# Second and fourth attention of an eight-stage transformer stack, changed from 128-row to 64-row TensorE tiles

## The chip, the cores and the metric

The kernel runs on one core of one Trainium2 chip. The metric is device microseconds for one launch. Three timed runs of the kernel before gave 1287.77, 1286.43 and 1281.38 us, a median of 1286.43 us. All durations below come from one further, profiled execution.

## The reference

Four batch entries of 256 tokens, 128 wide, with a context of 512 tokens, pass through eight stages: attention, mixture of experts, and so on, four times. The second and fourth attention (stages `a1` and `a3`) have 16 heads of 8 dimensions, queries from the 256 tokens and keys and values from the 512 context tokens:

```
q, k, v = x_norm @ Wq, ctx @ Wk, ctx @ Wv        # 16 heads of 8
scores  = (q . k) / sqrt(8), masked to -inf       # 256 x 512 for each head
out     = softmax(scores) @ v                     # 256 x 8 for each head
x       = x + concat(out) @ Wo + bo
```

`a1` masks with one mask for all tokens of a query tile, `a3` with a mask on the context and with biases on q, k and v. The experts of stages `f0` to `f3` and the first and third attention are computed elsewhere in the kernel and keep their order.

## The kernel before, in words

One loop of two iterations handles two batch entries (`r` = 0 and 1) each time, and walks through `a0, f0, a1, f1, a2, f2, a3, f3`, each for r = 0 and then r = 1. So `a1` and `a3` are passed eight times: four passes with r = 0, four with r = 1. The program is written out by hand for each engine, with semaphores between them; nothing is scheduled by a tool, so an engine that waits holds everything behind it in its own list.

Inside one pass of `attention` (called for `a1` and `a3`) the work is cut into 32 units, one for each head and each query tile of 128 tokens. A unit goes through five steps:

- `scores(u)` on PE (L705): one 128x512 product in rounded fp32 into a PSUM bank, bank 0 for even units and bank 2 for odd ones. The 128 contracted rows hold four heads, 32 rows each, since every head's 8 dimensions stand there four times, to carry the exact value as a rounded part and a rest. `qst_m`, which POOL makes (L504), is the queries with all heads but one put to zero.
- `add_bias(u)` on DVE (L1311): reads the bank, adds the mask, writes `prob` (a ring of four slots) and the row's extreme `negmax`. PE's `scores(u)` waits for the `add_bias` two units earlier.
- `exps(u)` on ACT (L1003): the exponential, in place in `prob`.
- `turn(u)` on PE (L718): four 128x128 transposes with `ident`, three units behind the scores.
- `copy_turned(u)` out of PSUM into `probT` or `probT_more`: DVE for even units (L1320), ACT for odd ones (L1010).

After each four heads (8 units), `av_both` on PE (L740) multiplies the values with the turned weights, in four tiles of 32 columns side by side, spread over three steps; ACT copies the result out (L1018, `o_raw`), PE turns it back (`turn_out`, L725), DVE divides (`normalize`, L1327 and L1328). `begin` starts the next stage's first products (L591 for an attention), here after the last `turn_out`. At the end come `L766` (turn the heads' output) and `L770` (output projection), and DVE adds into `X` (L1365). DVE also prepares the next stage's tokens in between (`ready_spread` L1154, `ready_normed` L1163, `ready_logits` L1432 to L1453 when a mixture follows).

The first attention `a0` is already in another form: `attention_pairs` handles two units together, with scores (L622) and transposes (L635) in tiles of 64 rows; it is not touched.

Of the kernel before, what the change touches and what calls it, by code (L numbers as in the profile page):

```python
# [14 lines left out]
ALU = mybir.AluOpType  # L15
# [24 lines left out]
def build(nc, a, out):  # L40
# [12 lines left out]
    with ExitStack() as ctx:  # L53
# [28 lines left out]
        lane8 = sb("lane8", [P, 4])  # L82
# [32 lines left out]
        with nc.sbuf_tensor("keysT", [P, HALF, KV0], F32) as keysT, \  # L115
                nc.sbuf_tensor("qm", [P, HEADS, S], F32) as qm:
            pass
        kst = sb("kst", [P, 4, S2], F32R)
        qst = sb("qst", [P, 4, S], F32R)
        qst_m = sb("qst_m", [P, HEADS, S], F32R)  # L120

        probT_more = sb("probT_more", [P, HALF * KV0 - 4 * S2 - 4 * S]).ap().rearrange("p (s k q) -> p s k q", s=3, k=CT)
        vals = sb("vals", [P, 6, 1024])

        vals_pad = vals[:, 0:2, :].rearrange("p a b -> p (a b)").rearrange("p (k h r) -> p k h r", k=CT, h=HEADS)
        prob = sb("prob", [P, 4, KV0])
        probT = sb("probT", [P, 24, P])
        probT_heads = probT[:].rearrange("p (s k t) q -> p s k (t q)", s=3, k=CT)
# [37 lines left out]
        names = ["bv_wide", "bv_out", "bo3", "stats", "rstd", "normed", "xT", "xnT", "x_done", "vals_zeroed",  # L166
# [33 lines left out]
        def turned_head(h):  # L200

            return (probT_heads if h % 6 < 3 else probT_more)[:, h % 3]
# [6 lines left out]
        def turned_unit(t, u):  # L209

            h, qt = unit(t, u)
            return turned_head(h)[:, :, P * qt:P * qt + P]

        def contracted(t, u):

            if t == "a0":
                old = u - 24 // (KV0 // P)
                return old // ATT[t]["hpc"] + 1 if old >= 0 else 0
            old = unit(t, u)[0] - 6
            return old // ATT[t]["hpc"] + 1 if old >= 0 else 0  # L220
# [10 lines left out]
        def since(t, r, name):  # L231
# [6 lines left out]
            if t[0] == "a":  # L238
# [6 lines left out]
                if t != "a0" and name in ("turned", "pt_dve", "pt_act"):  # L245
                    return units if name == "turned" else units // 2
# [36 lines left out]
        def stack_out(g, keys):  # L283

            return ps[:, (0, 2, 1, 3)[g], :] if keys else ps[:, 4 + g, 0:S]

        def turned_bank(u):

            return (4, 5, 1, 3)[u % 4]
# [22 lines left out]
        N_EARLY, N_REST = 16 * 7, 16 * 46  # L312
# [5 lines left out]
        def _(sp):  # L318
# [46 lines left out]
            with nc.allow_non_contiguous_dma(reason="128 biases into columns"):  # L365
                for j, n in enumerate(("bq", "bk")):
                    for k in range(4):
                        rest(bqk3[32 * k:32 * k + 32, j, :], a["L3_xattn_" + n].rearrange("(g r) -> r g", r=32))
# [71 lines left out]
        def _(pool):  # L440
# [24 lines left out]
            with pool.Fori(0, B // 2):  # L465
# [28 lines left out]
                for n, (t, r) in enumerate(RUNS):  # L494
                    if (t, r) == ("f0", 0):
# [4 lines left out]
                        nc.gpsimd.memset(vals_pad[:, :, :, 8:9], 1.0).then_inc(s["vals_zeroed"], 1)  # L500
                    if t in ("a1", "a3"):
                        for h in range(HEADS):
                            pool.wait_ge(s[t + "_ev_dve"], since(t, r, "ev_dve") + 2 * (h // 4) + 2)
                            nc.gpsimd.tensor_scalar(qst_m[:, h, :], qst[:, h // 4, :], lane8[:, h % 4:h % 4 + 1], 1.0,  # L504
# [10 lines left out]
        def _(pe):  # L515
# [67 lines left out]
            def stacked_projections(t, r, part):  # L583

                for g in (0, 1) if part == 0 else (2, 3):
# [3 lines left out]
                    for w, rhs in ((1, ctxT[:, r, :]), (0, xnT[:, r, :])):  # L589
                        for k in range(4):  # L590
                            m = mm(stack_out(g, w == 1)[32 * k:32 * k + 32, :], wqkv[t][:, w, 32 * g:32 * g + 32], rhs,  # L591
# [101 lines left out]
            def attention(t, r, after):  # L693
                nk, hpc, rows = ATT[t]["nk"], ATT[t]["hpc"], ATT[t]["rows"]
                half = nk // P // 2
                U = HEADS * NT

                def scores(u):
                    h, qt = unit(t, u)

                    pe.wait_ge(s[t + "_ev_dve"], since(t, r, "ev_dve") + (4 if u == 1 else 2 * (h // 4) + 2))
                    pe.wait_ge(s[t + "_qm"], since(t, r, "qm") + h + 1)
                    if u >= 2:
# [943 lines left out]
```

## Time and profile before

| | before |
|---|---|
| median of three runs | 1286.43 us |
| profiled execution's own time | 1286.15 us |
| its span | 1284.4 us |
| PE, DVE, ACT, POOL busy | 1124.4, 775.3, 705.9, 130.4 us |
| mean granted TensorE clock | 0.968 |

"Busy" of PE counts modelled ends of pipelined matmuls, so a busy PE is not a PE at its peak. The granted clock is the share of 2.4 GHz: 1.00 is 2.4 GHz and 0.50 is 1.2 GHz, and a stretch with a number between has some time at each. The program spends 1.75 us outside the span (1286.15 less 1284.4).

### The profile page before, as it was taken

The page shows a single profiled execution, that of the slowest core. Times are in us where ns is not written, and L with a number is a line of the kernel's source. Part 1 is how long each engine was busy: PE and PEld are TensorE (multiplying, and loading weights), DVE is VectorE, ACT ScalarE, POOL GpSimd, SP SyncE. Part 2 cuts the span into 40 slices and gives each one's busy share as a digit, 9 for nine tenths or more (in the row PEclk, how much of TensorE's full clock was granted, in tenths as well). Part 3 has the DMA queues.
Part 4 walks back from the last instruction along what each step waited for, and adds up shares of the span by engine and source line. Part 5 has one row for each costly group of instructions (what it writes and reads, how often), then busy time and mean ns, then how long its engine had stood idle before and what let it go on. Part 6 is the DMA issues. An engine that isn't in the chain of part 4 may idle for free. (4 is left out here: it accounts for less than half of the span.)

```text
span 1284.4 us, 25509 instructions
## 1 busy us (share of the span) xinstructions
PE 1124.4 (88%) x9480; PEld 837.6 (65%) x9480; DVE 775.3 (60%) x2418; ACT 705.9 (55%) x1402; POOL 130.4 (10%) x241
## 2 busy tenths in 40 slices
PE   3989999999887997898959999989998879978988
PEld 1567577876455894557826666779655658844678
DVE  3586486668675437684236855866767653376842
ACT  1565476348663545675416645753667634466843
POOL 2000000020211202020000000000202112021100
PEclk9999999999998998999979999999998979989999
DMA  6400000030000003001040000000400000030010
GB/s 159 122 2 2 1 2 2 1 117 16 1 1 1 1 2 98 1 1 50 5 116 1 3 1 2 2 3 1 132 1 1 2 1 1 2 98 2 1 50 9
DMA packets 36204, 32.57 MB, mean 25 GB/s; under 512 B 6167, under 2 KB 28398, under 8 KB 35950
## 3 DMA queue, kind: packets, MB, share of 16 engines
q1 hardware_dynamic: 36078, 30.88, 8.2%
q8 instruction: 80, 1.31, 0.4%
q14 instruction: 46, 0.38, 0.1%
HBM read 30.35 MB, written 0.52 MB: 24 GB/s over the span
## 5 line engine op out<-in xcount | busy, mean ns | idle before, releaser
L1003 ACT ACTIVATE prob<-prob,negmax 128x512 f32<-128x512 f32 x256 | 179.7, 721 | 36.1 <-DVE negmax L1311 35.0
L1311 DVE CUSTOM_DVE_ANT_0 prob<-ps,bias 128x512 f32<-128x512 f32 x256 | 171.2, 684 | 31.1 <-PE ps L705 27.7
L718 PE MATMUL ps<-ident,prob 128*128 128x128 f32 x1024 | 155.1, 276 | 2.9 <-ACT prob L1003 2.8
L844 PEld LDWEIGHTS ps<-big,keysT 128*128 128x128 f32 x1184 | 144.6, 192 | 8.2 <-DVE keysT L1514 4.4
L844 PE MATMUL ps<-big,keysT 128*128 128x128 f32 x1184 | 146.6, 276 | 2.8 <-DVE keysT L1514 2.7
L1230 DVE CUSTOM_DVE_ANT_0 prob<-ps,bias 128x768 f32<-128x768 f32 x128 | 121.2, 951 | 42.5 <-PE ps L622 42.2
L705 PE MATMUL ps<-kst,qst_m 128*128 128x512 f32 x256 | 122.8, 485 | 23.6 <-DVE negmax L1311 19.5
L718 PEld LDWEIGHTS ps<-ident,prob 128*128 128x128 f32 x1024 | 127.0, 142 | 22.5 <-ACT prob L1003 6.0
L1100 ACT ACTIVATE keysT<-ps,bup_f 128x256 f32<-128x256 f32 x244 | 102.3, 477 | 57.9 <-PE ps L820 57.6
L951 ACT ACTIVATE prob<-prob,negmax 128x768 f32<-128x768 f32 x128 | 120.0, 937 | 13.2 <-DVE negmax L1230 7.2
L820 PE MATMUL ps<-xnT,big 128*128 128x256 f32 x448 | 107.3, 384 | 5.0 <-ACT keysT L1100 5.0
L1524 DVE SCALAR_TENSOR_TENSOR tok<-ps,comb,tok 128x128 f32<-128x128 f32 x192 | 57.2, 344 | 80.6 <-PE ps L844 77.7
L622 PE MATMUL ps<-keysT,qm 64*128 64x512 f32 (+1 forms) x512 | 98.8, 502 | 7.5 <-DVE qm L1215 2.9
L659 PE MATMUL ps<-probT,vals 128*64 128x128 f32 x1536 | 98.0, 277 | 2.8 <-DVE probT L1238 2.8
L705 PEld LDWEIGHTS ps<-kst,qst_m 128*128 128x128 f32 x256 | 48.0, 190 | 74.7 <-issue 67.1
L958 ACT COPY probT<-ps 128x384 f32<-128x384 f32 x128 | 61.2, 478 | 60.8 <-PE ps L635 60.0
L820 PEld LDWEIGHTS ps<-xnT,big 128*128 128x128 f32 x448 | 81.8, 192 | 16.2 <-ACT keysT L1100 6.5
L659 PEld LDWEIGHTS ps<-probT,vals 128*64 128x64 f32 x1536 | 82.7, 137 | 7.2 <-DVE probT L1238 3.2
L635 PEld LDWEIGHTS ps<-ident,prob 64*128 64x128 f32 x1536 | 65.0, 139 | 30.9 <-issue 17.2
L635 PE MATMUL ps<-ident,prob 64*128 64x64 f32 x1536 | 73.2, 226 | 12.8 <-DVE probT L1238 6.6
L1238 DVE COPY probT<-ps 128x384 f32<-128x384 f32 x128 | 70.9, 554 | 15.7 <-PE ps L635 14.3
L504 POOL TENSOR_SCALAR qst_m<-qst,lane 128x256 fp32r<-128x256 f32 x128 | 58.5, 479 | 209.4 <-DVE qst L1377 118.2
(191 smaller groups left out, 1692.4 us busy)
## 6 DMA issues: line engine op xcount, KB each, us to landing
big<-in_L_ffn_We_dram SPq DMA_DIRECT2D x4, 1024.0 KB, 7.5
big<-in_L_ffn_W_dram SPq DMA_DIRECT2D x4, 1024.0 KB, 8.0
big<-in_L_ffn_We_dram SPq DMA_DIRECT2D x16, 128.0 KB, 4.8
big<-in_L_ffn_rw_dram SPq DMA_DIRECT2D x2, 1024.0 KB, 5.3
big<-in_L_ffn_sw_dram SPq DMA_DIRECT2D x4, 512.0 KB, 8.2
tok<-in_ctx_dram SPq DMA_DIRECT2D x6, 256.0 KB, 3.2
ctxT<-in_ctxT_dram SPq DMA_DIRECT2D x6, 256.0 KB, 3.8
wkv<-in_L_xattn_Wkv_dram SPq DMA_DIRECT2D x1, 1024.0 KB, 7.7
```

Source lines behind the costliest of these rows:

```text
L622: x = mm(ps[:, 2 * j + bank, 0:hi - lo], qm[d, c, P * qt:P * qt + P], keysT[d, c, lo:hi], start=True, stop=True)
L635: x = tr(ps[:, 4 + g, 64 * k:64 * k + 64], prob[q, u % 4, P * k:P * k + P], ident[q, q])
L659: x = mm(ps[rows * j:rows * j + rows, 6, P * qt:P * qt + P], vals[:, k, 64 * h:64 * h + 64], probT[:, turned_at(2 * m + j) + k, :], start= ...
L705: m = mm(ps[:, 2 * (u % 2), :], qst_m[:, h, P * qt:P * qt + P], kst[:, h // 4, :], start=True, stop=True)
L718: m = tr(ps[:, turned_bank(u), P * k:P * k + P], prob[:, u % 4, P * k:P * k + P], ident[:])
L820: m = mm(ps[:, u % 4, 0:S], w_up[t][:, e, P * c:P * c + P], xnT[:, r, :], start=True, stop=True)
L844: m = mm(ps[:, 4 + n % 2, P * k:P * k + P], hT[:, u % 8 // 2, u % 2, P * k:P * k + P], w, start=(c == 0), stop=(c == nch - 1))
L951: f(p, p, ACT.Exp, bias=negmax[:, u:u + 1], scale=-1.0, accum_out=lsum[:, h, qt:qt + 1]) \
L1003: f(p, p, ACT.Exp, bias=negmax[:, u:u + 1], scale=-1.0).then_inc(s[t + "_exped"], 1)
L1100: f(h, ps[:, u % 4, 0:S], {"f1": ACT.Silu, "f2": ACT.Gelu, "f3": ACT.Relu}[t], bias=b_up[t][:, col:col + 1]).then_inc(s[t + "_act"], 1)
L1230: v.tensor_tensor_reduce(out=prob[:, u % 4, 0:nk], in0=sc, in1=bias0[:], scale=-scale, scalar=NEVER, op0=ALU.add, op1=ALU.min, accum_out=n ...
L1311: v.tensor_tensor_reduce(out=prob[:, u % 4, 0:nk], in0=sc, in1=bias, scale=-scale, scalar=NEVER, op0=ALU.add, op1=ALU.min, accum_out=negma ...
```

## The change

The second and fourth attention go through the scores in pairs of units. The two 64-row halves of the array hold two heads each; `scores(p)` issues two 64x512 products, one in each half, into banks 0 and 1, so `qst_m` needs 8 entries instead of 16. For the halves to hold whole heads the projection's weights are laid out anew: POOL copies each head's 8 columns four times into `vals` (two copies of 128x1024, once for each iteration, in stage `f0`), and 24 more small DMAs load the biases in that order. The transposes become eight 64-row tiles for each unit, 128x64 each, into two banks of a group of four (2 to 5). Each pair's turned weights are copied out by DVE (one half) and ACT (the other) into one `probT_heads`. Transposes and copies come two pairs behind the scores, the values `av_both` in two steps, and `prob` is a ring of six. `begin` for the next stage stands ahead of the last `turn_out`.

```diff
-                    if u >= 2:
-                        pe.wait_ge(s[t + "_biased"], since(t, r, "biased") + u - 1)
-                    m = mm(ps[:, 2 * (u % 2), :], qst_m[:, h, P * qt:P * qt + P], kst[:, h // 4, :],
-                           start=True, stop=True)
-                    m.then_inc(s[t + "_scores"], 1)
+                    if p >= 1:
+                        pe.wait_ge(s[t + "_biased"], since(t, r, "biased") + 2 * p)
+                    for j in range(2):
+                        d = slice(64 * j, 64 * j + 64)
+                        mm(ps[:, j, :], qst_m[d, h, P * qt:P * qt + P], kst[d, c, :], start=True, stop=True) \
+                            .then_inc(s[t + "_scores"], 1)
...
-                    for k in range(CT):
-                        m = tr(ps[:, turned_bank(u), P * k:P * k + P], prob[:, u % 4, P * k:P * k + P], ident[:])
+                    for j in range(2):
+                        pe.wait_ge(s[t + "_exped"], since(t, r, "exped") + 2 * p + j + 1)
+                        for k in range(CT):
+                            for g in range(2):
+                                q, n = slice(64 * g, 64 * g + 64), 64 * (CT * j + k)
+                                m = tr(ps[:, 2 + 2 * (p % 2) + g, n:n + 64], prob6[q, (2 * p + j) % 6, P * k:P * k + P],
+                                       ident[q, q])
...
-                for i in range(U + 5):
-                    if i < U:
-                        scores(i)
-                    if 3 <= i < U + 3:
-                        turn(i - 3)
-                    if i == U + 4:
-                        av_both(HEADS // hpc - 1, range(CT))
-                    elif i >= 12 and (i - 12) % 8 < 3:
-                        av_both((i - 12) // 8, ([0, 1], [2], [3])[(i - 12) % 8])
-                    elif i >= 16 and (i - 12) % 8 == 4:
-                        turn_out((i - 16) // 8)
+                for p in range(pairs + 2):
+                    if p < pairs:
+                        scores(p)
+                    if p >= 2:
+                        turn(p - 2)
+                    c, k = divmod(p - per - 2, per)
+                    if c >= 0 and k < 2:
+                        av_both(c, (2 * k, 2 * k + 1))
+                    if c >= 0 and k == 3:
+                        turn_out(c)
...
                 nch = HEADS // hpc
+                av_both(nch - 1, range(CT))
+                begin(*after)
                 turn_out(nch - 1)
-                begin(*after)
...
-                for i in range(U + 3):
-                    if i >= 17 and (i - 17) % 8 == 0:
-                        normalize((i - 17) // 8)
-                    if i < U:
-                        add_bias(i)
+                for p in range(pairs + 2):
+                    if p < pairs:
+                        add_bias(2 * p)
+                        add_bias(2 * p + 1)
+                    if p >= 2:
+                        copy_turned(p - 2)
+                    c, k = divmod(p - per - 2, per)
+                    if c >= 0 and k == 3:
+                        normalize(c)
...
+                        pool.wait_ge(w_rest, N_REST)
+                        for a_t, row in (("a1", 3), ("a3", 4)):
+                            heads = wqkv[a_t][:, 0:2, :].rearrange("p w (h o r) -> p (w h) o r", o=1, r=8)
+                            nc.gpsimd.tensor_copy(vals[:, row, :].rearrange("p (h k r) -> p h k r", k=4, r=8),
+                                                  heads.broadcast_to([P, 2 * HEADS, 4, 8])).then_inc(s["four_times"], 1)
```

PE's list from the start of an `a1` pass, before. `L705` are scores, `L718` transposes; the semaphores in brackets are what the instruction waits for.

```order
L705 MATMUL ps<-kst,qst_m 128x512 [waits a1_qm,a1_ev_dve] x2
L705 MATMUL ps<-kst,qst_m 128x512 [waits a1_biased,a1_qm,a1_ev_dve] x2
L718 MATMUL ps<-ident,prob 128x128 [waits a1_ev_act,a1_ev_dve,a1_exped]
L718 MATMUL ps<-ident,prob 128x128 x3
L705 MATMUL ps<-kst,qst_m 128x512 [waits a1_biased,a1_qm,a1_ev_dve]
L718 MATMUL ps<-ident,prob 128x128 [waits a1_exped]
```

The same place in the changed kernel, where scores are `L712` and transposes `L728`:

```order
L712 MATMUL ps<-kst,qst_m 128x512 [waits a1_qm,a1_ev_dve]
L712 MATMUL ps<-kst,qst_m 128x512
L712 MATMUL ps<-kst,qst_m 128x512 [waits a1_biased,a1_qm,a1_ev_dve]
L712 MATMUL ps<-kst,qst_m 128x512
L712 MATMUL ps<-kst,qst_m 128x512 [waits a1_biased,a1_qm,a1_ev_dve]
L712 MATMUL ps<-kst,qst_m 128x512
L728 MATMUL ps<-ident,prob 128x64 [waits a1_exped,a1_ev_act,a1_ev_dve]
L728 MATMUL ps<-ident,prob 128x64 x7
L728 MATMUL ps<-ident,prob 128x64 [waits a1_exped]
L728 MATMUL ps<-ident,prob 128x64 x7
```

Before, each unit's scores wait for one `add_bias`, and the next bank is already full. Now a pair's scores wait until both earlier `add_bias` are done, and six scores stand ahead of the first transpose.

PE's list at the end of an `a1` pass with r = 0, changed kernel (`L752` values, `L737` turning the output back, `L597` the next pass's projections, `L778` turning the heads' output):

```order
L728 MATMUL ps<-ident,prob 128x64 [waits a1_exped]
L728 MATMUL ps<-ident,prob 128x64 x7
L737 MATMUL ps<-ident,o_raw 128x128 [waits a1_o_raw]
L737 MATMUL ps<-ident,o_raw 128x128
L752 MATMUL ps<-probT_heads,vals 32x256 [waits a1_oT,a1_pt_act,a1_pt_dve]
L752 MATMUL ps<-probT_heads,vals 32x256 x15
L597 MATMUL ps<-ctxT,vals 32x512 [waits four_times,xnT]
L597 MATMUL ps<-ctxT,vals 32x512 x3
L737 MATMUL ps<-ident,o_raw 128x128 [waits a1_o_raw]
L737 MATMUL ps<-ident,o_raw 128x128
L778 MATMUL ps<-ident,on 128x128 [waits a1_oT]
```

The next pass's projections (the start of them is shown) now stand between the last values and the last `L737`; before, the two stood the other way round. The last values wait for `a1_oT`, the third `normalize`, which now comes after the last copy in DVE's list:

```order
L1331 COPY probT_heads<-ps 128x2x4x64 [waits a1_av,a1_turned] x3
L1338 RECIPROCAL linv<-ps 128x2x4 [waits a1_r]
L1339 TENSOR_TENSOR on<-ps,linv 128x2x32 [waits dve_step]
L1369 TENSOR_TENSOR tok<-tok,bo_a 128x128 x2
L1338 RECIPROCAL linv<-ps 128x2x4 [waits a1_r,dve_step]
```

The three copies of pairs 13, 14 and 15 stand together, and the third division behind them.

## Rows read from the trace of the kernel before

**Rows 1.** The page: busy time of the engines, share of the span, instructions.
```profile
PE 1124.4 (88%) x9480; PEld 837.6 (65%) x9480; DVE 775.3 (60%) x2418; ACT 705.9 (55%) x1402; POOL 130.4 (10%) x241
```

**Rows 2.** ACT's exponentials: count, busy us, mean ns, idle before.
```profile
L1003 ACT ACTIVATE prob<-prob,negmax 128x512 f32<-128x512 f32 x256 | 179.7, 721 | 36.1 <-DVE negmax L1311 35.0
```

**Rows 3.** PE in order of time, passes a1 r=0 and r=1: start, us, line.
```profile
282.52 0.71 PE L705 MATMUL ps<-kst,qst_m 128*128 128x512 f32 x2
...
318.32 0.50 PE L705 MATMUL ps<-kst,qst_m 128*128 128x512 f32 x1
...
321.74 0.42 PE L740 MATMUL ps<-probT,vals 128*32 128x256 f32 x3 [0.72 <-DVE probT_more L1320]
...
336.13 0.71 PE L705 MATMUL ps<-kst,qst_m 128*128 128x512 f32 x2
...
370.53 0.50 PE L705 MATMUL ps<-kst,qst_m 128*128 128x512 f32 x1
```

**Rows 4.** PE, DVE in order of time, start of pass a1 r=1.
```profile
337.26 0.08 DVE L1311 DVE_READ_ACCUMULATOR2_ANT negmax<- 128x1 f32 x1
...
337.49 1.08 PE L705 MATMUL ps<-kst,qst_m 128*128 128x512 f32 x2 [0.65 <-DVE negmax L1311]
...
338.00 0.69 DVE L1311 CUSTOM_DVE_ANT_0 prob<-ps,bias 128x512 f32<-128x512 f32 x1
...
339.23 0.69 DVE L1320 COPY probT<-ps 128x512 f32<-128x512 f32 x1
...
339.83 0.68 DVE L1311 CUSTOM_DVE_ANT_0 prob<-ps,bias 128x512 f32<-128x512 f32 x1
```

**Rows 5.** PE in order of time, a unit with two key tiles of values.
```profile
304.11 0.47 PE L705 MATMUL ps<-kst,qst_m 128*128 128x512 f32 x1 [0.30 <-DVE negmax L1311]
304.42 0.60 PE L718 MATMUL ps<-ident,prob 128*128 128x128 f32 x4
304.95 0.41 PE L740 MATMUL ps<-probT_more,vals 128*32 128x256 f32 x2
...
305.95 0.50 PE L705 MATMUL ps<-kst,qst_m 128*128 128x512 f32 x1
```

**Rows 6.** PE in order of time in `a0`: 64-row transposes, then 64-row scores.
```profile
62.18 0.59 PE L635 MATMUL ps<-ident,prob 64*128 64x64 f32 x12
62.60 1.51 PE L622 MATMUL ps<-keysT,qm 64*128 64x512 f32 x8
63.95 0.53 PE L635 MATMUL ps<-ident,prob 64*128 64x64 f32 x12
```

**Rows 7.** Stretches of a1 r=0: PE, PEld, DVE, ACT, POOL busy, clock, DMA.
```profile
286.00:288.00 2.00, 2.00 (x10) 1.78 (x9) 1.45 (x4) 1.90 (x5) 0.64 (x2) 0.54 1.05 363
...
290.00:292.00 2.00, 1.85 (x15) 1.52 (x13) 1.90 (x6) 2.00 (x4) 0.00 (x0) 1.00 0.36 98
```

**Rows 8.** PE in order of time while the clock was low.
```profile
287.03 0.77 PE L705 MATMUL ps<-kst,qst_m 128*128 128x512 f32 x1
287.60 1.06 PE L718 MATMUL ps<-ident,prob 128*128 128x128 f32 x4
```

**Rows 9.** DVE in order of time in a1 r=1: other work between the biases.
```profile
344.07 0.48 DVE L1154 BATCH_NORM_STATS2 stats<-tok 128x6 f32<-128x128 f32 x2
...
344.76 0.66 DVE L1311 CUSTOM_DVE_ANT_0 prob<-ps,bias 128x512 f32<-128x512 f32 x1
...
348.37 0.60 DVE L1163 TENSOR_SCALAR nrm<-tok,mv,rstd 128x128 f32<-128x128 f32 x2
...
353.85 0.20 DVE L1327 RECIPROCAL linv<-ps 128x8 f32<-128x8 f32 x1
...
365.57 0.14 DVE L1432 TENSOR_TENSOR logit<-bgate_f,ps 128x8 f32<-128x8 f32 x1
...
366.84 0.69 DVE L1311 CUSTOM_DVE_ANT_0 prob<-ps,bias 128x512 f32<-128x512 f32 x1
```

**Rows 10.** POOL by shape.
```profile
L504 POOL TENSOR_SCALAR qst_m<-qst,lane 128x256 fp32r<-128x256 f32 x128 | 58.5, 479 | 209.4 <-DVE qst L1377 118.2 <-DVE qst L1374 91.2
```

More of the change, by code:

```diff
@@ L244, in since @@
                     return 1
-                if t != "a0" and name in ("turned", "pt_dve", "pt_act"):
-                    return units if name == "turned" else units // 2
+                if t != "a0" and name in ("scores", "turned", "pt_dve", "pt_act"):
+                    return units if name in ("scores", "turned") else units // 2
+                if t != "a0" and name == "qm":
+                    return HALF
                 return {"proj": nj, "ev_dve": (nj + 1) // 2, "ev_act": nj // 2, "qproj": HALF,
@@ L709, in turn, with scores @@
-                def turn(u):
-                    pe.wait_ge(s[t + "_exped"], since(t, r, "exped") + u + 1)
-                    if u == 0:
+                hpc, rows = ATT[t]["hpc"], ATT[t]["rows"]
+                pairs, per = HEADS * NT // 2, NT * hpc // 2
+                def scores(p):
+                    c, qt = divmod(p, per)[0], p % NT
+                    h = 2 * c + p % per // NT
+                    pe.wait_ge(s[t + "_ev_dve"], since(t, r, "ev_dve") + max(4, 2 * c + 2))
+                    pe.wait_ge(s[t + "_qm"], since(t, r, "qm") + h + 1)
+                    if p >= 1:
[4 more added lines that the diff above has]
+                            .then_inc(s[t + "_scores"], 1)
@@ L1018, in copy_out @@
                     nc.scalar.copy(o_raw[:, c % 2, :], ps[:, 6, 0:S]).then_inc(s[t + "_o_raw"], 1)
-                lag = 8
-                for i in range(U + lag + 1):
-                    if i >= lag and (i - lag) % (NT * hpc) == NT * hpc - 1:
-                        copy_out((i - lag) // (NT * hpc))
-                    if 3 <= i < U + 3 and (i - 3) % 2:
-                        copy_turned(i - 3)
-                    if i < U:
-                        exps(i)
-                    if after and i == 18:
+                for p in range(pairs + 2):
+                    if p >= 2:
+                        copy_turned(p - 2)
+                    if p < pairs:
+                        exps(2 * p)
+                        exps(2 * p + 1)
+                    c, k = divmod(p - per - 2, per)
+                    if c >= 0 and k == 2:
+                        copy_out(c)
+                    if after and p == 9:
                         ready_tokens(*after)
-                    if after and i == (U + 4 if after[0] == "f1" else 27):
+                    if after and p == (pairs + 1 if after[0] == "f1" else 14):
                         ready_router(*after)
+                copy_out(HEADS // hpc - 1)
                 act.wait_ge(s[t + "_on"], since(t, r, "on") + 1)
```

148 lines of the change are left out of this document (73 added, 75 removed).

## The prediction

> **What bounds the kernel now.** I read the page first. PE is busy 88% of the span, DVE 60%, ACT 55% [rows 1]: TensorE is the engine to look at, but that is a mean over stages of which the change touches two. So next I took those two, in PE's list in order of time. A pass of `a1` with r = 0 has its first scores at 282.52 and its last at 318.32, 35.80 us; the pass with r = 1 runs from 336.13 to 370.53, 34.40 us [rows 3]. The passes of `a3` and of the second iteration differ from these by 0.9 us at most in the same view, so eight passes hold 4 x (35.80 + 34.40) = 280.8 us of scores, a fifth of the span. That is where a gain can come from.
>
> Inside a pass two regimes alternate. In units without values DVE and ACT are the limit: on DVE one bias follows the other, and a copy takes its place of 339.83 - 339.23 = 0.60 us [rows 4]; a pair of units needs two biases of 0.61 and one copy of 0.60, 1.82 us, or 0.91 for a unit. ACT needs nearly as much: its exponential has a mean of 0.721 us [rows 2], though consecutive ones start closer than that. In units with values PE is the limit: scores at 304.11, transposes at 304.42, values at 304.95, next scores at 305.95, 1.84 us for a unit with two key tiles, where DVE needs 0.91 [rows 5]. So PE's time only matters in three units of eight, and the change can win there only what lies above DVE's pace.
>
> **The full-clock sum, part by part.**
>
> *The chain that a pair makes.* This is the part on which most rests. Before, scores wait for the bias two units back, so a full bank is always ready. Now the pair's scores wait for both biases, and both banks are empty when they start. The trace of before has this chain once, at a pass's start, before transposes begin: the first bias's extreme is out at 337.26 + 0.08 = 337.34, the scores that wait for it start at 337.49, the bias on them at 338.00: 0.66 us [rows 4]. From that bias to the end of its pair's second extreme it is 339.23 + 0.08 - 338.00 = 1.31 (the second extreme is taken as the copy starts). The pair is then 0.66 + 1.31 = 1.97 us. The copy between fills 0.60 less 0.08 = 0.52 of the 0.66, so DVE stands 0.13 idle in each pair. Fifteen pair steps are 29.55 us.
>
> *DVE's other work* is now on the chain except for that 0.13: token statistics 344.76 - 344.07 = 0.69, net 0.56; normalizing tokens 0.60, net 0.47; two `normalize` ahead of the last pair, of which the first operation is 0.20 and the second I take as the same, net 0.27 each [rows 9]. Sum 31.12 us for r = 0. With r = 1 a mixture follows and its logits add 366.84 - 365.57 = 1.27 [rows 9]: 32.39.
>
> *PE's own time in a pair with values.* Scores 0.31 to the next instruction if the halves run together; 16 transposes by the 12 of `a0`, which take 62.60 - 62.18 = 0.42, are 0.56 [rows 6]; a gap of 0.10 and two key tiles 1.00 [rows 5]. Sum 1.97: exactly the chain, so it costs nothing here, but it has no slack either.
>
> *ACT*: two exponentials and a copy are about DVE's 1.82, under 1.97; hidden.
>
> *Gain in the passes*: 35.80 - 31.12 = 4.68 and 34.40 - 32.39 = 2.01, four times each: -26.8 us.
>
> *The end of a pass.* Before, the last values start 321.74 - 318.32 = 3.42 after the last scores [rows 3]. Now, from the last pair's scores: 0.51 to the bias, 1.31 to the second extreme, 0.15 and 0.72 for the exponential [rows 2, 4], which makes 2.7, on ACT behind a copy, so 3.0; the last eight transposes 0.3 and their drain 0.2 to 0.3; the copy 0.6; and then `normalize` of the third group, which the last values wait for and which now comes behind the last copy in DVE's list, 0.4 and a signal, 4.8 in all. +1.4 for each of eight passes: +11.0. `begin` ahead of the last `turn_out` costs nothing before an attention, since PE does the same two things in the other order, and about 0.2 before a mixture: +0.8.
>
> *POOL*: two copies of 1024 columns in each iteration, ahead of the statistics that DVE waits for in `f0`. No row shows such a copy; the nearest is 0.479 us for 256 columns [rows 10], so 1.9 each. DVE and PE have most of that to spare there; between 0 and 3.8 for each iteration I take 0.7: +1.4. POOL's halved `qst_m` and its eighths are hidden. The 24 small DMAs delay SP's list at the start; what is behind them in it is wanted first by `f0`, after both passes of `a0`, so I take 0. Without that cover each would cost its issue.
>
> At full clock: 1286.15 - 26.8 + 11.0 + 0.8 + 1.4 = 1272.6.
>
> **The clock.** In the pass with r = 0, PE gave four scores between 282.52 and the first transposes, and the granted clock fell from 2.4 to 1.2 GHz: 0.54 in the stretch from 286, back at 1.00 by 290, after PE had been busy without a break [rows 7]. Now those first 4 us hold two pairs' scores in tiles of half the rows, half as much array work as before, and then each pair without values gives PE 0.87 us of work in 1.97. So I expect the fall in every pass, and since at 1.2 GHz PE is still not filled by scores and transposes alone, I expect it to last until values come, in pair 6. Low-clock prices: the scores' own time is 0.77 instead of 0.47, so the chain is 0.30 longer [rows 5, 8]; in a pair with values PE needs 0.57 for the scores (287.60 - 287.03), 0.9 for transposes (between 0.56 unchanged and 1.12 doubled) and 0.1 + 1.85 for values: 3.4, which is 1.43 more. Each pass: 3.7 pairs at 0.30 and 1.2 pairs at 1.43, 2.8 us; eight passes +22.4. The gaps around pairs 8, 9 and 12, 13 can bring more falls; between none and sixteen I take five, +7.2. Clock: +29.6 (bounds 0 and 45).
>
> The Trainium skill ("TensorE: Matmul & The Clock Gate", Part 4: PE-mode transpose) says that transposes don't count as work for the clock. Against it stands that the clock came back while most of PE's work was transposes [rows 7, 8]. By that rule the low stretches would be longer still; that is rival 3.
>
> **Sum.** 1272.6 + 29.6 = 1302.2, against the profiled execution's 1286.15, which is 0.3 from the median of 1286.43. Forecast 1302, slower by 1.2%.
>
> **Rivals.**
>
> 1. *The clock comes back at once.* If the fall lasts a single short spell, with scores and transposes in half-height tiles enough to end it, each pass pays two pairs at 0.30, 4.8 in all: 1277, faster by 0.7%. For it: in `a0` the same 64-row forms run, and the page shows no fall there. Against: there every pair has its values between the transposes. The point from which it decides: whether pair 6 is entered at 2.4 GHz.
> 2. *The two halves don't run side by side in rounded fp32.* `a0` shows it only for plain fp32: 8 records of scores in 63.95 - 62.60 = 1.35 us [rows 6]. A serial second half is 0.21 more for PE, which has no slack in six pairs with values: 6 x 8 x 0.21 = 10. With rival 1: 1287. The change would then not do what it says, and nothing would be seen.
> 3. *The clock falls again in every group of heads*: sixteen later falls instead of five, 11 x 1.43 = 15.7 more: 1318.
>
> **How the numbers follow.** Forecast 0.46, with its own range 1291 to 1312 (tails and transposes each 5 off); rival 1 0.31; rival 2 or a mix of half the clock's cost 0.15; rival 3 0.08. The range is cut at 1268, which holds nearly all of rival 1, and at 1316. About 0.5% is what a measurement of this kernel can tell from no change, 1280.0 to 1292.9. Faster 0.30 (rival 1), same 0.22 (rival 2, a little of both neighbours), slower 0.48.
>
> **What would show it.** Step from one pair's first bias to the next 1.97 us at full clock, with DVE idle 0.13 on the scores; scores of both halves starting within 0.05; granted clock 0.50 in the first 8 to 12 us of each pass's scores and back in pairs 6 or 7; values after the last scores 4.8 us. If the first and last scores lie under 33 us apart in both kinds of pass, the clock part is wrong and rival 1 holds. If a pair takes under 1.9 us, the chain was mis-sized; if the second half's scores start 0.2 later, rival 2.

## The result

The kernel after takes 1293.32 us (median of 5 runs, 1292.98 to 1294.08), the kernel before 1286.43 (1281.38 to 1288.57): a ratio of 1.0058, 95% interval 1.0035 to 1.0082. It is 0.6% slower where 1.2% was forecast; the direction was right and the size twice too large. The profiled execution of after took 1294.08 us with a span of 1292.3, 7.9 more than the span of before.

**The profile after.** The page says little by itself: PE has less work than before [rows 1], and the kernel is slower.

```profile
PE 1081.1 (84%) x10504; PEld 814.5 (63%) x10504; DVE 779.9 (60%) x2418; ACT 697.0 (54%) x1402; POOL 105.6 (8%) x181
```

Next the passes, as in [rows 3]: PE in order of time, the pass of `a1` with r = 0 and then r = 1. L712 is now the scores, L752 the values, L737 `turn_out`, L829 the mixture's `up` in `begin`, L778 the transposes of the outputs.

```profile
282.77 0.49 PE L712 MATMUL ps<-kst,qst_m 64*128 64x512 f32 x2
...
317.10 0.51 PE L712 MATMUL ps<-kst,qst_m 64*128 64x512 f32 x2
...
321.87 1.50 PE L752 MATMUL ps<-probT_heads,vals 128*32 128x256 f32 x24 [0.65 <-DVE on L1339]
...
336.50 0.50 PE L712 MATMUL ps<-kst,qst_m 64*128 64x512 f32 x2
...
371.02 0.50 PE L712 MATMUL ps<-kst,qst_m 64*128 64x512 f32 x2 [1.45 <-DVE negmax L1322]
...
375.76 1.93 PE L752 MATMUL ps<-probT_heads,vals 128*32 128x256 f32 x32 [0.65 <-DVE on L1339]
377.62 1.99 PE L829 MATMUL ps<-xnT,up_f 128*128 128x256 f32 x8
379.46 0.38 PE L737 MATMUL ps<-ident,o_raw 128*128 128x128 f32 x2
380.47 0.44 PE L778 MATMUL ps<-ident,on 128*128 128x128 f32 x2 [0.63 <-DVE on L1339]
```

From first to last scores it is 317.10 - 282.77 = 34.33 us (35.80 before) and 371.02 - 336.50 = 34.52 (34.40 before). The last values start 321.87 - 317.10 = 4.77 and 4.74 us after the last scores (3.42 to 3.43 before, but 3.86 in `a3` with r = 1).

The chain of a pair at full clock, PE and DVE in order of time. L1322 is the bias and its extreme, L1331 the copy:

```profile
309.50 0.69 DVE L1331 COPY probT_heads<-ps 128x512 f32<-128x512 f32 x1
...
309.73 0.50 PE L712 MATMUL ps<-kst,qst_m 64*128 64x512 f32 x2
...
310.23 0.69 DVE L1322 CUSTOM_DVE_ANT_0 prob<-ps,bias 128x512 f32<-128x512 f32 x1
...
310.85 0.69 DVE L1322 CUSTOM_DVE_ANT_0 prob<-ps,bias 128x512 f32<-128x512 f32 x1
...
311.46 0.08 DVE L1322 DVE_READ_ACCUMULATOR2_ANT negmax<- 128x1 f32 x1
...
311.69 0.50 PE L712 MATMUL ps<-kst,qst_m 64*128 64x512 f32 x2 [0.97 <-DVE negmax L1322]
```

0.50 from scores to bias, 1.23 to the start of the second extreme, 0.23 to the next scores: 1.96 us, forecast 1.97. DVE idles from the copy's end to 310.23, 0.13 if the copy takes its 0.60 of [rows 4]. It is the chain of [rows 4] carried through the whole pass. Now the same pass where the clock is low, PE in order of time, through the two pairs with the first values:

```profile
295.95 0.80 PE L712 MATMUL ps<-kst,qst_m 64*128 64x512 f32 x2 [0.82 <-DVE negmax L1322]
296.52 1.08 PE L728 MATMUL ps<-ident,prob 64*128 64x64 f32 x16
297.53 1.93 PE L752 MATMUL ps<-probT_heads,vals 128*32 128x256 f32 x16
299.39 0.76 PE L712 MATMUL ps<-kst,qst_m 64*128 64x512 f32 x2
299.99 0.66 PE L728 MATMUL ps<-ident,prob 64*128 64x64 f32 x16
300.58 1.07 PE L752 MATMUL ps<-probT_heads,vals 128*32 128x256 f32 x16
301.65 0.51 PE L712 MATMUL ps<-kst,qst_m 64*128 64x512 f32 x2
```

The pair at 1.2 GHz takes 299.39 - 295.95 = 3.44 us, forecast 3.4; the clock comes back 0.6 us into the next, which takes 2.26 here and 2.29 to 3.09 in the other passes. The stretches of the two passes, with the granted clock third from the right (columns as in [rows 7]; the first of them has 0.95 in before, the second 1.00):

```profile
282.77:317.11 34.34, 25.83 (x327) 17.64 (x326) 29.44 (x85) 28.48 (x48) 1.96 (x5) 0.75 0.25 76
336.50:371.03 34.53, 24.79 (x331) 17.63 (x330) 30.03 (x96) 26.86 (x47) 1.87 (x4) 0.80 0.01 1
```

**Where the 7.9 us came from**, by the starts of the same lines in all eight passes: scores -3.6 (280.1 to 276.4 us), last scores to last values +12.6, values to outputs +1.2, outputs to the sum x +2.0, and everything outside the passes -4.2. The last is no part of the change. 3.5 of the 4.2 lie in one place, the stretch from the sum x of `a1` with r = 1 to the first scores of `a3` in the second iteration, which takes 115.76 us in after and 119.21 in before:

```profile
1017.32:1136.53 119.21, 100.81 (x638) 84.21 (x639) 53.85 (x225) 48.35 (x108) 19.87 (x28) 0.90 0.07 21
```

In the first iteration the same stretch of before takes 117.25 us, with the same work. So a good part of this term may be the chance of the profiled execution, and the 7.9 is no more exact than that.

### The profile page after: what moved, and what is told of

It reads as the page before. It is cut to its first block and busy times, and to the rows that moved or that the text cites. A ratio compares the mean times of both kernels' runs of the same rounds, so it can differ in the third digit from the quotient of the medians.

```text
span 1292.3 us, 27245 instructions
## 1 busy us (share of the span) xinstructions
PE 1081.1 (84%) x10504; PEld 814.5 (63%) x10504; DVE 779.9 (60%) x2418; ACT 697.0 (54%) x1402; POOL 105.6 (8%) x181
## 5 line engine op out<-in xcount | busy, mean ns | idle before, releaser
L1322 DVE CUSTOM_DVE_ANT_0 prob<-ps,bias 128x512 f32<-128x512 f32 x256 | 166.3, 687 | 38.5 <-PE ps L712 36.3
L1014 ACT ACTIVATE prob<-prob,negmax 128x512 f32<-128x512 f32 x256 | 170.9, 720 | 10.6 <-DVE negmax L1322 10.5
L1243 DVE CUSTOM_DVE_ANT_0 prob<-ps,bias 128x768 f32<-128x768 f32 x128 | 121.2, 952 | 42.5 <-PE ps L628 42.2
L712 PE MATMUL ps<-kst,qst_m 64*128 64x512 f32 x256 | 78.1, 594 | 71.5 <-DVE negmax L1322 69.3
L728 PEld LDWEIGHTS ps<-ident,prob 64*128 64x128 f32 x2048 | 106.9, 168 | 14.5 <-issue 7.6
L728 PE MATMUL ps<-ident,prob 64*128 64x64 f32 x2048 | 106.9, 256 | 0.0
L1021 ACT COPY probT_heads<-ps 128x512 f32<-128x512 f32 x128 | 75.3, 588 | 51.5 <-PE ps L728 49.6
L712 PEld LDWEIGHTS ps<-kst,qst_m 64*128 64x128 f32 x256 | 31.6, 220 | 108.1 <-issue 107.0
L1331 DVE COPY probT_heads<-ps 128x512 f32<-128x512 f32 x128 | 87.7, 686 | 3.5 <-DVE comb L1492 1.8
L641 PEld LDWEIGHTS ps<-ident,prob 64*128 64x128 f32 x1536 | 65.0, 139 | 30.9 <-issue 17.2
L641 PE MATMUL ps<-ident,prob 64*128 64x64 f32 x1536 | 73.2, 227 | 12.8 <-DVE probT L1251 6.6
```

Of the source, the lines that this page charges most:

```text
L641: x = tr(ps[:, 4 + g, 64 * k:64 * k + 64], prob[q, u % 4, P * k:P * k + P], ident[q, q])
L712: mm(ps[:, j, :], qst_m[d, h, P * qt:P * qt + P], kst[d, c, :], start=True, stop=True) \
L728: m = tr(ps[:, 2 + 2 * (p % 2) + g, n:n + 64], prob6[q, (2 * p + j) % 6, P * k:P * k + P], ident[q, q])
L1014: f(p, p, ACT.Exp, bias=negmax[:, u:u + 1], scale=-1.0).then_inc(s[t + "_exped"], 1)
L1243: v.tensor_tensor_reduce(out=prob[:, u % 4, 0:nk], in0=sc, in1=bias0[:], scale=-scale, scalar=NEVER, op0=ALU.add, op1=ALU.min, accum_out=n ...
L1322: v.tensor_tensor_reduce(out=prob6[:, u % 6, :], in0=ps[:, u % 2, :], in1=bias, scale=-scale, scalar=NEVER, op0=ALU.add, op1=ALU.min, accu ...
```

## Experiments

Each kernel is compared with the kernel before, which was run again beside them (medians 1283.08, 1286.36 and 1287.35 us), so the ratios, and not the medians, are to be compared. "Passes" is the eight spans from a pass's first scores to its sum x, "rest" what remains of the span of the profiled execution, "clock" its mean granted clock. These three come from one execution each, which lies up to 8.2 us from its kernel's median (e10_full_turns; e8_light 6.6, e1_fill 4.2). The same kernel also varies by itself: 58 more executions of before took 1279.4 (at a mean clock of 0.975) to 1290.4 us (at 0.964). A difference of a few us in one "rest" therefore shows nothing by itself.

| kernel | median us | ratio to before (95%) | passes | rest | clock |
|---|---|---|---|---|---|
| before | 1286.43 | 1 | 370.0 | 914.4 | 0.968 |
| after | 1293.32 | 1.0058 (1.0035 to 1.0082) | 382.2 | 910.2 | 0.926 |
| e1_fill | 1276.71 | 0.9942 (0.9916 to 0.9969) | 359.6 | 919.6 | 0.960 |
| e1_turns | 1276.87 | 0.9945 (0.9925 to 0.9965) | 358.2 | 916.8 | 0.964 |
| e2_tail | 1308.08 | 1.0179 (1.0148 to 1.0210) | 383.3 | 921.3 | 0.915 |
| e3_split | 1271.78 | 0.9900 (0.9866 to 0.9934) | 354.4 | 918.6 | 0.931 |
| e4_combo | 1265.94 | 0.9866 (0.9833 to 0.9899) | 351.7 | 909.2 | 0.974 |
| e5_begin | 1288.26 | 1.0024 (1.0003 to 1.0046) | 375.1 | 909.0 | 0.930 |
| e6_first_two | 1289.81 | 1.0036 (1.0017 to 1.0056) | 372.9 | 913.3 | 0.943 |
| e7_late | 1279.85 | 0.9951 (0.9928 to 0.9974) | 349.8 | 928.2 | 0.958 |
| e8_light | 1257.46 | 0.9767 (0.9741 to 0.9793) | 341.2 | 921.1 | 0.959 |
| e9_medium | 1257.08 | 0.9783 (0.9755 to 0.9811) | 338.5 | 913.3 | 0.971 |
| e10_full_turns | 1307.29 | 1.0156 (1.0120 to 1.0191) | 391.2 | 922.6 | 0.943 |

### What the low clock costs: e1_fill, e1_turns, e6_first_two

```
+    def fill(p):
+        for _ in range({0: 10, 1: 10, 2: 6, 3: 6, 4: 6, 5: 6}.get(p, 0)):
+            lo, b = (0, 5) if p < 2 else (S, 7)
+            mm(ps[:, b, lo:lo + S], qst_m[:, 0, 0:P], kst[:, 0, 0:S], start=True, stop=True)
     ...
         if p >= 2:
             turn(p - 2)
+        fill(p)
```

> The kernel after, and in each of its eight passes extra matmuls whose results nobody reads: ten of 256 columns behind the scores of pair 0, ten behind those of pair 1, six in each of the pairs 2 to 5, behind the transposes. They lie in time in which TensorE has nothing to do (about 0.65 us of 1.1 in a pair). Theory A, the low clock is what keeps the change from winning: the granted clock stays at 2.4 GHz through the first 20 us of each pass, the pairs 2 to 5 take 1.96 instead of 2.26 us, the pair of the first values 1.97 instead of 3.44, a pass is 2.5 us shorter and the kernel 18 to 22 us: 1273. Theory B, the chain of bias, scores, bias and the longer end are the whole cost and the clock is a bystander: no change within 0.3% (1293), or slower by what the extra matmuls delay. Each theory leaves the last values 4.8 us behind the last scores.

The passes did what theory A said. The first pass and the two pairs of the low stretch above, in e1_fill:

```profile
282.36:313.18 30.82, 26.44 (x370) 19.87 (x369) 28.85 (x85) 28.12 (x48) 1.99 (x5) 1.00 0.28 85
```

```profile
294.68 0.50 PE L712 MATMUL ps<-kst,qst_m 64*128 64x512 f32 x2 [0.57 <-DVE negmax L1328]
...
296.64 0.50 PE L712 MATMUL ps<-kst,qst_m 64*128 64x512 f32 x2
```

The pair with values takes 296.64 - 294.68 = 1.96 us instead of 3.44, the clock is 1.00 instead of 0.75, and the scores of the pass 30.82 instead of 34.34, though PE is given more to do. The kernel is 1.2% faster than after and 0.6% faster than before. In the profiled execution the passes lost 22.6 us, a little over the 18 to 22 that theory A expected; but the span lost 13.1 and the median only 16.6, since the rest grew by 9.4 in that execution. The filler ended the low stretch at the start of every pass; it did not keep the clock up everywhere (the pass of `a1` with r = 0 in the second iteration fell at 20.8 us and took 32.07 instead of 30.82).

> As e1_fill, but the extra work is 128x128 transposes of the identity, nine, nine and five in a pair, of about the same TensorE time as the matmuls of e1_fill. Whether transposes hold the clock up: if they count as the matmuls do, the time and the granted clock come out as in e1_fill (1273); if they do not, the clock falls as in the kernel after and comes back at the same place, with the values of pair 6, and the time is 1293 or a little more, since the extra transposes take twice as long at the low clock.

The filler is `tr(ps[:, b, lo:lo + P], ident[:], ident[:])`. Time, passes and clock are those of e1_fill: in the first pass the clock is 1.00 again.

```profile
282.20:313.01 30.81, 25.12 (x363) 18.38 (x363) 28.84 (x85) 28.09 (x48) 1.97 (x5) 1.00 0.28 86
```

So here transposes keep the clock up as well as matmuls do; whether they would also bring it back up was not tried. The rule of the Trainium skill ("TensorE: Matmul & The Clock Gate", Part 4: PE-mode transpose), that they don't count, is not what this chip did with these fp32 transposes; the measurement decides.

> As e1_fill, with the extra matmuls in the pairs 0 and 1 only. Whether the first 4 us of scores alone bring the clock down, or the pairs 2 to 5 do as well, with scores and transposes of 0.87 us in 1.96. Forecast's reading (TensorE is too idle until the values come): the fall comes later, behind pair 2, lasts until the values as before, and the kernel gains 0 to 5 us: 1288 to 1293. Rival 1 of the forecast (scores and transposes in half-height tiles are enough): the clock stays up through pair 6 and the time is that of e1_fill, 1277.

The counts are `{0: 10, 1: 10}`. The time is 1289.8, as the forecast's reading expected. The fall comes 7.6 to 12.4 us into a pass instead of 2.1 to 5.4; the pair of the first values still takes 3.43 to 3.44 us, at the low clock, in every pass. Scores and transposes in half-height tiles alone don't keep the clock up in this order: rival 1 of the prediction is out.

### What the shared wait costs: e3_split

```
-    if p >= 1:
-        pe.wait_ge(s[t + "_biased"], since(t, r, "biased") + 2 * p)
     for j in range(2):
+        if p >= 1:
+            pe.wait_ge(s[t + "_biased"], since(t, r, "biased") + 2 * p - 1 + j)
```

> The kernel after, but each half of a pair's scores waits only for the bias that empties its own bank, instead of both halves for both biases. Theory A, the chain bias, scores, bias of 1.96 us comes from that shared wait: the first half can run under the second bias, DVE is never idle, and a pair without values takes 1.82 to 1.84 us at full clock; with values PE needs 0.2 more since the halves no longer run side by side (2.1 to 2.2), so that a pass is between 1 us shorter and 0.5 longer: 1285 to 1297. Rival: DVE and ACT set the 1.96 by themselves and nothing moves in the pairs without values, and the kernel is slower by 6 x 8 x 0.2 = 10 us: 1303.

Theory A holds. DVE and PE in order of time, the pass of `a3` with r = 1, at full clock:

```profile
554.41 0.68 DVE L1322 CUSTOM_DVE_ANT_0 prob<-ps,bias 128x512 f32<-128x512 f32 x1
...
555.25 1.02 PE L712 MATMUL ps<-kst,qst_m 64*128 64x512 f32 x2 [0.31 <-DVE negmax L1322]
...
555.63 0.69 DVE L1331 COPY probT_heads<-ps 128x512 f32<-128x512 f32 x1
...
556.23 0.68 DVE L1322 CUSTOM_DVE_ANT_0 prob<-ps,bias 128x512 f32<-128x512 f32 x1
```

Bias, bias and copy follow each other without a gap, 556.23 - 554.41 = 1.82 us a pair instead of 1.96, and the first pairs, which have no copies, take 1.35. The two halves no longer run side by side (the second starts 0.52 later), and at full clock a pair with values takes 2.0 to 2.4 (3.96 for the first at the low clock, which is still there). The passes are 27.8 us shorter than in after; 2.5 of that are the two later falls of after, which are missing here. About 2 us of each pass come from its first three pairs, which I had not singled out: without copies DVE wants only two biases, and the shared wait charges 1.96 there too. So the time, 1271.8, lies under the 1285 to 1297 expected.

### The end of a pass: e2_tail, e5_begin, e7_late

```
     # PE, p == pairs + 1                    # DVE, p == pairs + 1
+    turn_out(2)                        +    normalize(2)
     turn(p - 2)                             copy_turned(p - 2)
-    turn_out(2)                        -    normalize(2)
     ...
     av_both(nch - 1, range(CT))
-    begin(*after)
     turn_out(nch - 1)
+    begin(*after)
```

> The kernel after with two moves at the end of a pass. The third turn_out on PE and the third normalize on DVE come ahead of the last pair's transposes and copies instead of behind them; and the last turn_out stands before begin, as in the kernel before. Theory A, the end of a pass is set by last copy, normalize, last values, and begin delays the last group's outputs: the last values start 0.4 us sooner (4.35 instead of 4.75 behind the last scores) in each pass, and in the four passes with r = 1 the outputs come 0.2 sooner and x 0.9 sooner in a1; about -6 us, 1287. Rival: the last values wait for ACT's copy, not for normalize, and what begin no longer hides comes back at the start of the next stage: no change, 1293.

Wrong in direction: 1308, and the last values start 5.5 us after the last scores, not 4.35. PE, DVE and ACT in order of time, `a1` with r = 1 (here L1023 and L1333 are the copies, L1031 ACT's `copy_out`):

```profile
375.01 0.57 ACT L1023 COPY probT_heads<-ps 128x512 f32<-128x512 f32 x1
375.48 0.38 ACT L1031 COPY o_raw<-ps 128x256 f32<-128x256 f32 x1
...
375.91 0.44 PE L737 MATMUL ps<-ident,o_raw 128*128 128x128 f32 x2 [1.01 <-ACT o_raw L1031]
...
376.28 0.71 PE L728 MATMUL ps<-ident,prob 64*128 64x64 f32 x16
...
377.06 0.69 DVE L1333 COPY probT_heads<-ps 128x512 f32<-128x512 f32 x1 [0.21 <-PE ps L728]
```

The moved `turn_out` waits 1.01 us on PE for ACT's `copy_out`, which stands behind ACT's copy of pair 14; the last transposes are queued behind it and start at 376.28, though their probabilities were there. I had moved a wait ahead of work that didn't need it. The last scores to the last values cost 3.5 us more than in after, and the values to the outputs 6.2 more, since the clock now falls behind the last values (0.85 from last scores to outputs, `a1` with r = 1); the scores are 6.6 shorter with other falls, and x follows the outputs 2.0 sooner, as in before. Together the passes are only 1.1 us longer, and the rest is 11.1 longer: nine tenths of the 12.3 us by which the span grew lie outside the passes. Both kernels repeat well (after within 1.1 us, e2_tail within 4.3), so this is more than chance; how the edit brings it about was not shown.

> The kernel after, with the last turn_out ahead of begin as in the kernel before; nothing else. In e2_tail this stood together with the other move. Theory A, begin costs the passes with r = 1: their last outputs come 0.3 sooner and x 0.9 sooner in a1; four passes, -4 us, 1287. Theory B, begin ahead of turn_out fills the wait for the last normalize with work that keeps the clock up, and without it the clock falls behind the last values (as in e2_tail, from 40.1 to 43.5 us of the pass): no gain in the passes, and up to 10 us lost in what follows, 1293 to 1303.

```profile
374.20 1.93 PE L752 MATMUL ps<-probT_heads,vals 128*32 128x256 f32 x32 [0.65 <-DVE on L1339]
376.62 0.44 PE L737 MATMUL ps<-ident,o_raw 128*128 128x128 f32 x2 [0.48 <-ACT o_raw L1029]
376.89 1.89 PE L829 MATMUL ps<-xnT,up_f 128*128 128x256 f32 x8
378.62 0.38 PE L778 MATMUL ps<-ident,on 128*128 128x128 f32 x2
```

Values to outputs take 378.62 - 374.20 = 4.42 us instead of 4.71, and outputs to x 2.31 instead of 3.25 in `a1`, 1.59 instead of 1.65 in `a3`. That is what before had. Four passes: 2 x 1.22 + 2 x 0.35 = 3.1 us, theory A, and four times what the prediction put on this move (0.8). The passes are 7.1 us shorter in all; the other 4.0 are in the scores, where the falls came at other times. The medians say 5 us, with intervals that overlap, so only the 3.1 in the trace is shown.

e7_late is e4_combo (below) with this edit on DVE:

```
-    if after and p == 15 and after[0] != "f1":
-        ready_weights(*after)
     ...
-    if after[0] == "f1":
-        ready_weights(*after)
     dve.wait_ge(s[t + "_y"], since(t, r, "y") + NT)
     ...
+    ready_weights(*after)
```

> e4_combo, with DVE's routing weights (ready_weights) behind the pass's last sum x instead of ahead of the last copies or of that sum. They stand ahead of the last copies in a3 with r = 1, where the last values start 6.18 us behind the last scores instead of 4.74, and ahead of x in a1 with r = 1. Theory A, they are on the path there and beside other work in the mixture's start: the values in a3 with r = 1 start 1.4 sooner, x in a1 0.9 sooner, two passes each, 5 us less than e4_combo. Rival: the mixture's first experts wait for the weights, and the time comes back there: the same as e4_combo.

Theory A fails. x came 1.6 us sooner in `a1` with r = 1, but the values in `a3` with r = 1 came 0.66 later (5.75 us behind the last scores instead of 5.09), with the clock low there (0.84 from last scores to outputs, 1.00 in e4_combo), and the kernel is slower than e4_combo by 0.9%: the stage from x of `a1` r = 1 to the first scores of `a3` takes 123.66 us at a clock of 0.88 instead of 117.28 at 0.93. The same stage takes 121.2 to 121.9 us in e1_fill, e8_light and e10_full_turns, at a clock of 0.87. So about 2 of these 6.4 us are not the clock, an estimate from these rows, and that is about what x had gained: it fits the rival, the mixture that waits for the weights. No run shows it by itself.

### Both costs taken away: e4_combo, e8_light, e9_medium

e4_combo has the wait of e3_split and `fill(p, {1: 2, 2: 2, 3: 2, 4: 2, 5: 2})` between the halves, `fill(p, {0: 6, 1: 4, 2: 1, 3: 3, 4: 3, 5: 3, 8: 3, 12: 3})` behind the transposes.

> Both findings together in the kernel after: each half of the scores waits for its own bias (e3_split), and unused matmuls keep TensorE at work in the pairs 0 to 5, 8 and 12 of each pass (e1_fill; 256 columns each, two between the halves, one to six behind the transposes). If chain and clock are two separate costs, the gains add: in e3_split the pairs 6 and 7 still took 3.95 and 2.2 to 2.7 us at the low clock, against about 2.1 and 2.1 at the full one, so each pass loses 2.3 us and the kernel 18: 1253. If the two are one (the split raises TensorE's share so far that it needs no filler, and filler only delays the second halves), 1272 or slower.

The clock stayed up in every pass, and the pairs 6 and 7 took 1.92 each instead of 3.95 and 2.2 to 2.7. But the filler took time that was not free. PE in order of time (L714 scores, L730 transposes, L762 filler):

```profile
336.59 0.49 PE L714 MATMUL ps<-kst,qst_m 64*128 64x512 f32 x1
336.59 0.98 PE L730 MATMUL ps<-ident,prob 64*128 64x64 f32 x16
337.51 0.62 PE L762 MATMUL ps<-kst,qst_m 128*128 128x256 f32 x3
338.05 0.50 PE L714 MATMUL ps<-kst,qst_m 64*128 64x512 f32 x1
338.48 0.50 PE L762 MATMUL ps<-kst,qst_m 128*128 128x256 f32 x2
338.92 0.50 PE L714 MATMUL ps<-kst,qst_m 64*128 64x512 f32 x1
```

PE has no gap, so it sets the pair, 338.92 - 336.59 = 2.33 us instead of 1.82. The passes won 2.7 us on e3_split instead of 18. The rest was 9.4 shorter in the profiled executions, at a clock of 0.974 instead of 0.931; by the ratios the whole gain is 0.3%.

e8_light and e9_medium drop the filler between the halves and put the last `turn_out` ahead of `begin` (e5_begin). Behind the transposes stand `{0: 5, 1: 4, 2: 1, 3: 2, 4: 2, 5: 2}` and `{0: 5, 1: 4, 2: 2, 3: 3, 4: 3, 5: 3, 8: 2, 12: 2}`.

> The kernel after with the scores' halves waiting separately, the last turn_out ahead of begin as before, and fewer unused matmuls than e4_combo: five, four and one of 256 columns in the pairs 0, 1, 2, two each in the pairs 3 to 5, all behind the transposes, none between the halves, none in pairs 8 and 12. In e4_combo the pairs 3 to 5 took 2.33 us at full clock against 1.82 in e3_split, with the second half's scores 0.85 behind the first instead of 0.52: the filler stood in the way. Theory A (filler only in time that is free keeps the clock up too): the pairs 3 to 5 take 1.85, pass 1.8 us shorter than in e4_combo, and 3 us from the turn_out: 1250 to 1255. Rival (so little does not hold the clock): it falls as in e3_split, 1272 less 3, 1269.

> As e8_light with two unused matmuls in pair 2, three each in pairs 3 to 5 and two each in pairs 8 and 12. Theory A: the clock stays up, the pairs 3 to 5 take 1.85 to 2.0 us: 1252 to 1258. Rival (the split chain has no free time for three): 2.1 us and more in those pairs, 1260.

Both beat both kernels: 1257 us, 2.2% under before (0.9783, and 0.9767 for e8_light) and 2.7% under after. The pass of `a1` with r = 0 in e9_medium:

```profile
282.37:311.19 28.82, 27.43 (x351) 19.48 (x350) 28.09 (x85) 27.50 (x48) 1.98 (x5) 1.00 0.29 90
```

28.82 us from first to last scores, 7.0 less than before, and the pairs 3 and 4 take 1.76 and 1.82. DVE is now busy 28.09 of the 28.82 us, so the passes have little left under this order. With two fillers a pair (e8_light) the clock still fell once in each `a1` pass with r = 0, 11.1 us in (3.90 us for the pair with values instead of 2.44), with three it did not. That is in part why e8_light missed its 1250 to 1255. In both, the clock also fell once behind the last scores, in `a3` with r = 1 of the first iteration. The medians can't tell the two apart.

### One part undone: e10_full_turns

```
-    for k in range(CT):
-        for g in range(2):
-            q, n = slice(64 * g, 64 * g + 64), 64 * (CT * j + k)
-            m = tr(ps[:, 2 + 2 * (p % 2) + g, n:n + 64], prob6[q, (2 * p + j) % 6, P * k:P * k + P], ident[q, q])
+    for k in range(CT):
+        m = tr(ps[:, 2 + 2 * (p % 2) + j, P * k:P * k + P], prob6[:, (2 * p + j) % 6, P * k:P * k + P], ident[:])
```

> The kernel after with one part of the change undone: the transposes of a pair are eight of 128x128 instead of sixteen of 64x64 with two running side by side; DVE copies the first unit of the pair and ACT the second, instead of each a half of both. Order, waits, ring and 64-row scores stay. A pair's transposes then take about 1.04 us of TensorE instead of 0.56. Theory A (the chain sets the pairs without values, TensorE those with): 1.96 stays in the pairs without values, the pairs with values go from 1.96 to about 2.45 at full clock, six pairs in eight passes, +24 us; but TensorE is busy 1.35 of 1.96 us and the clock stays up, -18 to -22: 1290 to 1300. Rival (the small transposes are what makes pairs slow, or nothing): 1293 less the clock's 20, 1273, or with the clock falling as before 1315.

```profile
299.92 0.50 PE L711 MATMUL ps<-kst,qst_m 64*128 64x512 f32 x2
300.35 1.09 PE L725 MATMUL ps<-ident,prob 128*128 128x128 f32 x8
301.37 1.07 PE L748 MATMUL ps<-probT_heads,vals 128*32 128x256 f32 x16
302.37 0.50 PE L711 MATMUL ps<-kst,qst_m 64*128 64x512 f32 x2
```

The pair with values takes 2.45 us as worked out, pairs without values stay at 1.99 at full clock. Theory A also said that the clock stays up, and that was wrong: it fell in every pass, for 6.8 us instead of 13.7 and more, and a pair without values took 2.62 there. The last values came 5.67 us after the last scores instead of 4.77, which I had left out: 1307 instead of at most 1300. The 64-row transposes are the part of the change that pays: 1.02 us (301.37 - 300.35) down to 0.59 (300.58 - 299.99) for a pair at full clock. Without them the passes are 9.0 us longer, about half in the scores and half behind the last ones, with the shorter low stretch already in it.

## Why the prediction was wrong

*The chain* was right: 1.96 us for 1.97, halves starting 0.00 apart (rival 2 is out), the first pair with values exactly as long at full clock. e1_fill shows what the passes of the changed order take without the low clock: 30.82 us of scores with r = 0 (forecast 31.12; three of its four such passes), 32.11 and 32.54 with r = 1 (32.39). Four at 30.82 and two each at 32.11 and 32.54 are 252.6 us, 27.5 less than before; forecast 26.8.

*The end of a pass* was 4.74 to 4.80 after the last scores in six passes, forecast 4.8, and 6.18 in `a3` with r = 1: +12.6, forecast +11.0. There the clock fell 36.2 us into the pass. PE in order of time:

```profile
590.82 1.93 PE L752 MATMUL ps<-probT_heads,vals 128*32 128x256 f32 x16
...
592.68 1.56 PE L728 MATMUL ps<-ident,prob 64*128 64x64 f32 x32
```

The values take 592.68 - 590.82 = 1.86 us instead of 1.00, the last transposes stand behind them, and DVE, done with the routing weights at 592.92, idles 0.91 until its copy at 593.82. So it is the low clock, and not the weights, that made these two passes longer.

*`begin` ahead of the last `turn_out`* was sized at 0.8 and cost 3.1 (e5_begin). I had counted its own delay of the outputs (0.2 in a pass, measured 0.29) and not what the last group's `normalize` lets go on: the routing weights and x behind it, 0.94 later in `a1`.

*The clock* is the first of the two steps that failed, and only by its size. Its mechanism held in every pass: the fall 2.1 to 5.4 us in, until the pairs with the first values, 0.30 for a pair and 1.48 for the pair with values (3.44 for 1.96). The eight first falls cost 21.4 us in the scores, forecast 22.4. What failed is the sentence "between none and sixteen I take five, +7.2". The number was near: four came. But only two lay within the scores (30.9 to 34.3 us into the `a1` passes with r = 0), 1.24 and 1.21, 2.5 in all, so that the clock cost the scores 23.9 instead of 29.6. The other two are those at the end of `a3` with r = 1. They cost about 2.0 together, an estimate: 6.18 is 2.32 over before's 3.86, and in the other passes the end grew by 1.33. The whole clock is then about 25.9, and the ends without it 10.6 for the forecast's 11.0.

*The rest of the span* is the second step that failed: "between 0 and 3.8 for each iteration I take 0.7: +1.4" puts everything outside the passes but POOL's copies at nothing, and it came out at -4.2. The copies take 1.04 us each instead of the 1.9 taken; no row of `after` shows PE delayed by them. What moved is the clock in stages that nobody edited. The stage from x of `a1` r = 1 to the first scores of `a3`, first iteration, has the same work in before, after and e1_fill:

```profile
380.69:497.94 117.25, 98.41 (x639) 82.38 (x639) 54.05 (x225) 48.17 (x108) 20.20 (x28) 0.93 0.07 22
```

```profile
383.71:499.45 115.74, 97.72 (x637) 82.26 (x635) 54.43 (x225) 47.22 (x106) 18.65 (x25) 0.94 0.06 19
```

```profile
377.78:499.05 121.27, 102.99 (x637) 85.78 (x635) 54.26 (x225) 47.63 (x106) 18.71 (x25) 0.87 0.06 21
```

Where the clock is 0.94 it takes 115.7 us, at 0.93 117.3 (e4_combo 117.28), at 0.90 118.8 (e3_split), at 0.89 120.9 (e9_medium), at 0.87 121.3. Nothing edited lies in it. I had taken the stages around the passes as fixed, and these rows show that they are not: their time follows the granted clock. They do not show that the edit is what moved the clock. Inside one execution of e9_medium the stage takes 120.94 us in the first iteration and 117.42 in the second, inside that of before 117.25 and 119.21, and whole executions of before differ by 11 us. Against mere chance stand e2_tail and after, which each repeat within a few us and differ by 15, though their passes differ by 1.1. How much of the -4.2 comes from the moved work and how much from the execution that was profiled stays open.

The difference to the forecast of 16.0 us is then: later falls and size of the first ones, within the scores, -5.7, rest of the span -5.6, first-to-last scores at full clock -0.7, ends of passes and outputs +4.0 (1.6, 0.4, 2.0; the 1.6 holds the 2.0 of the two falls behind the scores). Sum -8.0; measured 7.9 instead of 16.0. By these terms the direction came out right, since low clock and longer ends outweigh the shorter chain as forecast; most of the miss in size, 5.6 of 8.0, is the term whose cause stays open.

## What to carry to other kernels

When a faster form leaves TensorE waiting on a chain, look at the granted clock in that stretch before counting the gain: here PE's waiting went with low stretches that cost the passes 24 us, and unused matmuls or transposes in time that was truly free gave 23 of them back there, and 17 in the kernel's time. Let each half of a double buffer wait for its own release; the shared wait cost more than the two halves side by side brought. And don't judge a change of 1% by its own stage alone: list passes and rest apart, and run the old kernel often: its own executions lay 11 us apart here, with mean clocks from 0.976 to 0.964.

## What the hardware showed that I had not expected

- 128x128 fp32 transposes of the identity held the granted clock at 1.00 just as fp32r matmuls did (e1_turns, e1_fill).
- Sixteen 64-row transposes take 0.59 us at full clock and 1.01 at 1.2 GHz (297.53 - 296.52), eight of 128 rows 1.02 at full clock: at 1.2 GHz the small form is as fast as the large one at 2.4.
- A stage of 115.7 us with the same instructions took 121.3 us, 5% more, where the granted clock was 0.87 instead of 0.94; within one execution of before it took 117.25 and 119.21 us.
